# New instruction orders for all five engines in an attention and mixture-of-experts kernel, up to its tenth projection

## The chip, the cores and the metric

The kernel runs on one core of one Trainium2 chip. The metric is the time of one execution on the device, in microseconds (us), as the median of several runs. A core has a matrix engine (PE), a vector engine (DVE), a scalar engine (ACT), GpSimd (POOL) and a queue engine (SP) that here issues transfers only. Each engine works through its own list of instructions in order and meets the others only at semaphores.

## The reference, cut to what matters

```python
x = x + cross_attention(layernorm(x), ctx, ctx)     # x 2x256x128, ctx 2x512x128
    # qk = q @ k.T, times a per-key factor from four rows of q; softmax; @ v
x = x + ffn(layernorm(x))
    # res = x; n = layernorm(x)*g1+be1; x = res + n + (n @ mix_w + mix_b)
    # res = x; n = layernorm(x)*g2+be2
    # probs = softmax(n @ router_w); the two largest of 8 are kept, not renormalised
    # h = silu(n @ w1[e] + b1[e]); y = h @ w2[e] + b2[e]   # every expert, every token
    # x = res + sum_e combine[t, e] * y[t, e]              # F = 512, D = 128, E = 8
```

All is float32, and all eight experts are computed for all 512 tokens.

## The kernel before, in words

**Tiling.** The 512 tokens are four tiles of 128, numbered 0 to 3. Tiles 0 and 1 are batch 0, tiles 2 and 3 batch 1. The order of work among them is 1, 0, 3, 2. A hidden layer is 8 experts times 4 chunks of 128, so chunks 0 to 31. To keep float32 precision every large product is three passes in a faster format: the weights and the activations are each split in a high part (a cast, w1h, w2h, hidh) and a low part (the difference, w1l, w2l, hidl), and `three_passes` (L1048, L1049, L1052) multiplies high by high, low by high, and high by low.

**Front part.** Keys are scaled (`scale_key`), turned on PE (`turn_key`) and copied out of PSUM by ACT (`keys_turned`); queries go through `make_query`, `turn_query` and `query_turned`. For each tile follow `scores` (PE), `row_max` and `scale_max` (DVE), `softmax` (ACT), `turn_probs` (PE), `probs_turned` (a copy), `attend` (PE), `attended` (DVE), the statistics of the first norm (`x1_stats`, `aggregate1`, `variance1` on DVE, `rstd1_of` on POOL), `turn_x1`, `x1_turned`, `mix`, then `make_zb`, `make_x2`, the statistics of the second norm (`x2_stats`, `aggregate2`, `variance2` on DVE, `rstd2_of` on POOL), and `make_u2` (L734 on DVE, L500 on ACT). `turn_u2` turns two tiles into a batch's half; `n2_high` and `n2_turned` write it as a high part and in full, and `n2_low` (L756) makes the low part. u2 shares its buffer with the queries and is shown as qn.

**Expert part.** Chunks 0 to 4 are computed half by half (`early_high` L1035 and L1036, `early_low` L1041), so that batch 0 can start before batch 1 is there; `logits` (L1027) makes the router's product. From chunk 5 on `hidden(n)` does all tokens in three passes. `silu` (L570, ACT) activates a chunk, `high_part` (L577, ACT; for chunks 0 and 1 L880 on DVE) casts it, `low_part` (L886, DVE) makes the low part, and `project(n)` multiplies it with w2 in three passes. In the loop at the end of PE's list hidden(n) and project(n-6) alternate. `project_last` (L1091) does the last expert, whose output goes out token by token.

**The router.** `route_top`, then `route_largest`, `route_pick` and `route_weights` on DVE make the weights of the experts; PE turns them (`turn_weights`, L1099), DVE copies them (`route_turned`, L874), SP writes them out and spreads them over all partitions; `weigh(e)` (L897) multiplies an expert's sum with them and POOL adds it up (L424).

**What sets the order.** Five lists written out by hand, one for each engine. Hidden chunks take five PSUM banks in turn, so hidden(n) waits until low_part of the chunk before it in that bank is done:

```python
if n >= MORE:                      # MORE = 7, FC = 4, H_BANKS = 5
    pe.wait_ge(hidl_ready, n - MORE + 1 if n < MORE + FC else n - H_BANKS + 1)
```

The weights' high parts (`first_high(e)` L463 on ACT and L605 on DVE, `second_high(e)` L467 and L609) and their low parts on POOL (`first_low(e)` L365, `second_low(e)` L369) are dealt out among the same lists. `keep_warm` (L954) issues products whose result nobody reads.

Of the kernel before, what the change touches and what calls it, by code (L numbers as in the profile page):

```python
# [13 lines left out]
P = 128  # L14
# [5 lines left out]
def xattn_moe_kernel(nc: bass.Bass, x, ctx_kv, g1, be1, mix_w, mix_b, g2, be2, router_w, w1, b1, w2, b2, out):  # L20
# [22 lines left out]
    ROUTE_AT = 2  # L43
    ROUTE_TURNED_AT = 6
# [15 lines left out]
    with ExitStack() as stack:  # L60
# [8 lines left out]
        scale_ps, const_ps, prep_ps = bank[5], bank[1], bank[3]  # L69
        kT_ps = [bank[4], bank[6]]  # L70
        qT_ps = [bank[3], bank[0], bank[5], bank[7]]
        score_ps = [bank[4], bank[2], bank[1], bank[0]]
        pT_ps = [(bank[5], bank[7]), (bank[3], bank[6]), (bank[0], bank[4]), (bank[7], bank[5])]
        attn_ps = [bank[4], bank[2], bank[7], bank[6]]
        x1T_ps = [bank[2], bank[6], bank[1], bank[5]]
        mix_ps = [bank[3], bank[1], bank[6], bank[4]]
# [115 lines left out]
        qn_by_pool = sem("qn_by_pool")  # L192
        qn_made = [(qn_by_dve, [1, 2]), (qn_by_pool, [0, 3])]
        q_tp_by_pe = sem("q_tp_by_pe")
        q_tp_made = [(q_tp_by_pe, [0, 1, 2, 3])]
# [25 lines left out]
        x1s_made = [(x1s_by_act, [2, 0, 3, 1])]  # L221
        pT_tp_by_pe = sem("pT_tp_by_pe")
        pT_tp_made = [(pT_tp_by_pe, [(1, 0), (1, 1), (0, 0), (0, 1), (3, 1), (3, 0), (2, 0), (2, 1)])]
# [3 lines left out]
        kvs_made = [(kvs_by_dve, [(0, 2), (1, 1), (1, 3)]), (kvs_by_act, [(0, 1), (0, 0), (0, 3), (1, 0)]), (kvs_by_pool, [(1, 2)])]  # L227
        qT_by_dve = sem("qT_by_dve")
        qT_by_act = sem("qT_by_act")
        qT_made = [(qT_by_dve, [1]), (qT_by_act, [0, 2, 3])]  # L230
        pT_by_dve = sem("pT_by_dve")
        pT_by_act = sem("pT_by_act")
        pT_made = [(pT_by_dve, [(1, 1), (3, 1)]), (pT_by_act, [(1, 0), (0, 0), (0, 1), (3, 0), (2, 1), (2, 0)])]
        x1T_by_act = sem("x1T_by_act")
        x1T_made = [(x1T_by_act, [1, 0, 3, 2])]
# [88 lines left out]
        def _(pool):  # L324
# [51 lines left out]
            def make_query(i):  # L376
                pool.wait_ge(var0_ready[i // TB], 1)
                nc.gpsimd.tensor_scalar(qn[:, i], xs[:, i], meanvar[:, i, 0:1], None, ALU.subtract).then_inc(qn_by_pool, 1)
# [36 lines left out]
            for e in range(E - 2):  # L415
# [4 lines left out]
                if e:  # L420
                    pool.wait_ge(y_part_ready, e + 1)
                    if e > 1:
                        pool.wait_ge(acc_ready, e - 1)
                    nc.gpsimd.tensor_tensor(acc, acc if e > 1 else y_part[:, 0], y_part[:, e % 2],  # L424
                                            ALU.add).then_inc(acc_ready, 1)

        @block.scalar
        def _(act):
# [49 lines left out]
            def spread_be1():  # L478
                act.wait_ge(const_ready, 1)
                nc.scalar.activation(be1_wide[:], ident[:], ACT.Identity, bias=const_cols[:, BE1], scale=0.0).then_inc(be1_ready, 1)  # L480

# [35 lines left out]
            scale_turned()  # L517
            scale_key(0, 1)
            scale_key(0, 0)
            scale_key(0, 3)  # L520
            scale_key(1, 0)
            keys_turned(0)
            query_turned(0)
            keys_turned(1)
            constants_turned()
            spread_be1()
# [689 lines left out]
```

## Time and profile before

| what | us |
|---|---|
| median of 3 runs | 77.45 |
| the three runs | 77.45, 75.75, 77.73 |
| the profiled execution, its whole time | 75.85 |
| its span, first to last instruction | 74.0 |

The rest of the whole time, 1.85 us, lies before the first and after the last instruction. Busy time in the profile is the time in which an engine executes; a gap that a semaphore ended is put down to the instruction that released it. In the timeline an instruction's own duration is a little longer than the step to the next one, as neighbours overlap at their ends.

### The profile page before, as it was taken

To read this page: it belongs to the slowest core of one execution; us is meant where nothing else is said; L and a number is where in the kernel's file an instruction comes from. 1 tells how busy PE (TensorE), PEld (TensorE's weight loads), DVE (VectorE), ACT (ScalarE), POOL (GpSimd) and SP (SyncE) were. 2 spreads that over 40 slices of the span, in tenths; PEclk is the share of its full clock that TensorE was granted. 3 is DMA by queue.
4 is the path that set the end of the run, shared out by engine and by line. 5 is a ranking of instruction groups with operands and counts; after the bars stand their busy time and mean duration, and the time that the engine had idled before them with its cause. 6 is when DMAs were issued, how large, how long until landed. Compare 5 with 4: busy or idle time off the path is not lost.

```text
span 74.0 us, 1242 instructions
## 1 busy us (share of the span) xinstructions
PE 69.0 (93%) x355; PEld 53.2 (72%) x356; DVE 54.1 (73%) x166; ACT 53.2 (72%) x111; POOL 38.8 (52%) x47
## 2 busy tenths in 40 slices
PE   5999999999788799999899999999999999999970
PEld 2266547999356797888488888888788788789960
DVE  1376489799999649899996886989876476804580
ACT  3466669969987496999999978878887887630000
POOL 5409738483759289980677580009919307490000
PEclk9999999999999999999999999999999999999999
DMA  0877799999920000000002997000000000000013
GB/s 3 242 193 194 142 351 314 319 338 334 325 78 0 0 0 0 0 0 0 0 9 105 338 272 261 24 0 0 4 0 0 0 0 0 0 9 4 0 33 109
DMA packets 9267, 7.41 MB, mean 100 GB/s; under 512 B 728, under 2 KB 7340, under 8 KB 9260
## 3 DMA queue, kind: packets, MB, share of 16 engines
q1 hardware_dynamic: 8444, 6.93, 31.3%
q10 hardware_dynamic: 816, 0.39, 1.8%
q8 instruction: 3, 0.05, 0.3%
q14 instruction: 4, 0.03, 0.1%
HBM read 7.04 MB, written 0.28 MB: 99 GB/s over the span
## 4 chain that ended last, share of the span: by engine, by line
PE 61%; DVE 20%; ACT 5%; POOL 4%; issue 4%; DMA 2%; POOLq 0%; DVEq 0%
PE bank L1048 14%; PE bank L1049 14%; PE bank L1052 14%; PE bank L958 6%; PE bank L1091 5%; PE bank L982 5%; DVE hidl L886 4%; POOL rstd L346 2%; DMA xrows<-in_x_dram 2%; PE bank L954 2%; DVE qn L734 2%; POOL rstd L350 2%; ACT bank L570 2%; DVE x L691 1%; DVE x L716 1%
## 5 line engine op out<-in xcount | busy, mean ns | idle before, releaser
L886 DVE TENSOR_TENSOR hidl<-bank,hidh 128x512 fp32r<-128x512 f32 x28 | 19.0, 685 | 6.1 <-ACT hidh L577 5.9
L570 ACT ACTIVATE bank<-bank,const_cols 128x512 f32<-128x512 f32 x28 | 19.1, 689 | 3.2 <-PE bank L1052 3.2
L577 ACT CAST hidh<-bank 128x512 fp32r<-128x512 f32 x26 | 16.2, 624 | 0.0
L365 POOL TENSOR_TENSOR w1l<-w1s,w1h 128x512 fp32r<-128x512 f32 x8 | 10.7, 1339 | 5.5 <-DVE w1h L605 3.6
L424 POOL TENSOR_TENSOR pT<-pT 128x512 f32<-128x512 f32 x5 | 6.5, 1304 | 12.0 <-DVE pT L897 11.8
L1049 PE MATMUL bank<-hidh,w2l 128*128 128x512 f32 x28 | 11.2, 399 | 0.0
L1048 PE MATMUL bank<-hidh,w2h 128*128 128x512 f32 x28 | 11.2, 399 | 0.0
L1052 PE MATMUL bank<-hidl,w2h 128*128 128x512 f32 x28 | 11.2, 398 | 0.0
L1048 PE MATMUL bank<-n2h,w1h 128*128 128x512 f32 x27 | 10.8, 400 | 0.2 <-DVE hidl L886 0.2
L1052 PE MATMUL bank<-n2l,w1h 128*128 128x512 f32 x27 | 10.7, 396 | 0.0
L1049 PE MATMUL bank<-n2h,w1l 128*128 128x512 f32 x27 | 10.7, 396 | 0.0
L369 POOL TENSOR_TENSOR w2l<-w2s,w2h 128x512 fp32r<-128x512 f32 x7 | 9.2, 1314 | 2.2 <-DVE weight L869 2.2
L954 PE MATMUL bank<-const-bfloat16-1.0 128*128 128x128 bf16 (+1 forms) x23 | 6.7, 405 | 0.8 <-PEq L1206 0.8
L897 DVE SCALAR_TENSOR_TENSOR pT<-bank,const_cols,weight_all 128x512 f32<-128x512 f32 x7 | 5.1, 742 | 3.1 <-PE bank L1052 3.1
L1048 PEld LDWEIGHTS bank<-hidh,w2h 128*128 128x128 f32 x28 | 5.3, 189 | 1.5 <-issue 0.3
L1048 PEld LDWEIGHTS bank<-n2h,w1h 128*128 128x128 f32 x27 | 5.1, 188 | 1.6 <-DVE hidl L886 0.4
L1052 PEld LDWEIGHTS bank<-hidl,w2h 128*128 128x128 f32 x28 | 5.3, 188 | 1.2
L1049 PEld LDWEIGHTS bank<-hidh,w2l 128*128 128x128 f32 x28 | 5.3, 189 | 1.2
L1052 PEld LDWEIGHTS bank<-n2l,w1h 128*128 128x128 f32 x27 | 5.1, 189 | 1.2
L1049 PEld LDWEIGHTS bank<-n2h,w1l 128*128 128x128 f32 x27 | 5.1, 188 | 1.2
L954 PEld LDWEIGHTS bank<-const-bfloat16-1.0 128*128 128x128 bf16 x24 | 3.0, 137 | 2.2 <-issue 2.1
L570 ACT ACTIVATE probs<-bank,const_cols 128x512 f32<-128x512 f32 x4 | 2.8, 689 | 1.9 <-PE bank L1052 1.9
(134 smaller groups left out, 130.3 us busy)
## 6 DMA issues: line engine op xcount, KB each, us to landing
w1s<-in_L_ffn_w_dram SPq DMA_DIRECT2D x8, 256.0 KB, 5.1
w2s<-in_L_ffn_w_dram SPq DMA_DIRECT2D x8, 256.0 KB, 5.4
weight_all<-weight_rows SPq DMA_DIRECT2D x7, 256.0 KB, 4.9
kv<-in_ctx_dram ACTq DMA_DIRECT2D x1, 256.0 KB, 3.0
xs<-in_x_dram SPq DMA_DIRECT2D x2, 128.0 KB, 3.2
kv<-in_ctx_dram SPq DMA_DIRECT2D x1, 256.0 KB, 3.8
out_dram<-result SPq DMA_DIRECT2D x2, 64.0 KB, 1.5
out_dram<-result ACTq DMA_DIRECT2D x2, 64.0 KB, 1.6
```

Source lines behind the costliest of these rows:

```text
L365: nc.gpsimd.tensor_tensor(w1l[:, e], w1s[:, e], w1h[:, e].bitcast(F32), ALU.subtract).then_inc(w1l_ready, 1)
L369: nc.gpsimd.tensor_tensor(w2l[:, e], w2s[:, e], w2h[:, e].bitcast(F32), ALU.subtract).then_inc(w2l_ready, 1)
L424: nc.gpsimd.tensor_tensor(acc, acc if e > 1 else y_part[:, 0], y_part[:, e % 2], ALU.add).then_inc(acc_ready, 1)
L570: nc.scalar.activation(activated(n), chunk_ps(n)[:], ACT.Silu, bias=const_cols[:, n:n + 1]).then_inc(hid_ready, 1)
L577: nc.scalar.copy(hidh[:, n % H_BUFS], activated(n)).then_inc(hidh_ready, 1)
L886: nc.vector.tensor_tensor(hidl[:, n % H_BUFS], activated(n), hidh[:, n % H_BUFS].bitcast(F32), ALU.subtract).then_inc(hidl_ready, 1)
L897: nc.vector.scalar_tensor_tensor(out=y_part[:, e % 2], in0=y_ps[e % Y_BANKS][:], scalar=const_cols[:, bias:bias + 1], in1=weight_all[:, e] ...
L954: nc.tensor.matmul(ps[:, 0:columns], ones[:, 0:P], ones[:, 0:columns], start=True, stop=True)
L958: return nc.tensor.transpose(dst[:, n * P:(n + 1) * P], src, ident[:])
L1048: nc.tensor.matmul(ps, high, moving_high, start=start, stop=False)
L1049: nc.tensor.matmul(ps, low, moving_high, start=False, stop=False)
L1052: return nc.tensor.matmul(ps, high, moving_low, start=False, stop=stop)
```

## The change

The four lists of ACT, DVE, POOL and PE are new up to the tenth projection (project(9)); the loops behind them go on as before, from chunk 16 (`LISTED_HIDDEN`), 12 (`LISTED_SILUS`) and 11 (`LISTED_LOWS`). SP's list of transfers is unchanged. With the order, some steps change engine: the queries are all made on DVE; query_turned(3), x1_turned(1), spread_be1, second_high(0) and second_high(3) go from ACT to DVE; first_high(0) and second_high(1) go to ACT (first_high(1) from ACT to DVE); first_high(4) and second_high(4), DVE's before too, stand in its written list; one of the four shifted(i) goes to POOL and the other three behind the first activations; the keys are dealt out anew. The router's steps stand split among low_part(0) to low_part(7). The PSUM banks of the front part are dealt out anew, and some keep_warm products are fewer. Maximum and bias of the exponential stay two instructions.

The core of the diff (the semaphore lists follow from the orders):

```diff
-            make_query(0)
-            scale_key(1, 2)
+            scale_key(0, 1)
+            scale_key(1, 0)
+            x_rstd(0)
             mix_and_one()
-            make_query(3)
-            x_rstd(0)
             x_rstd(1)
             first_low(0)
             first_low(1)
+            mix_constant()
             rstd1_of(1)
-            mix_constant()
             rstd1_of(0)
...
             rstd2_of(2)
             second_low(0)
-
-            pool.wait_ge(n2l_ready[B - 1], 1)
             first_low(2)
+            first_low(3)
+            shifted(0)
             second_low(1)
-            first_low(3)
             second_low(2)
-            for i in range(T):
-                residual(i)
-
             pool.wait_ge(weight_ready, 1)
             second_low(3)
+            residual(0)
+            first_low(4)
+            residual(1)
+            residual(2)
+            residual(3)
+            second_low(4)
...
+            scale_turned()
+            scale_key(0, 2)
+            keys_turned(0)
+            scale_key(1, 3)
+            constants_turned()
+            scale_key(1, 2)
+            query_turned(0)
+            first_high(0)
+            keys_turned(1)
+            softmax(1)
+            scale_mix()
+            query_turned(2)
+            softmax(0)
+            probs_turned(1, 1)
+            probs_turned(0, 1)
+            softmax(3)
+            probs_turned(0, 0)
+            be1_through_mix()
+            mix_weights()
+            softmax(2)
...
+            make_u2(1)
+            first_high(2)
+            n2_high(0)
+            n2_turned(0)
+            n2_turned(1)
+            silu(0)
+            silu(1)
+            router_silu()
+            silu(2)
+            high_part(2)
+            silu(3)
+            silu(4)
+            high_part(3)
+            silu(5)
+            high_part(4)
+            high_part(5)
+            second_high(1)
+            silu(6)
+            second_high(2)
+            silu(7)
+            high_part(6)
+            high_part(7)
+            silu(8)
+            high_part(8)
+            silu(9)
+            high_part(9)
+            shifted(1)
+            silu(10)
+            high_part(10)
+            silu(11)
+            shifted(3)
+            shifted(2)
...
-            shift1_of(1)
             aggregate2(2)
             variance2(2)
             n2_low(0)
             make_u2(3)
-            shift1_of(0)
             make_u2(2)
             n2_high(1)
             n2_low(1)
-            second_high(1)
...
+            shift1_of(1)
+            second_high(0)
+            route_top()
+            low_part(0)
+            route_inverse()
+            low_part(1)
+            low_part(2)
+            low_part(3)
+            route_gates()
+            route_largest()
+            first_high(4)
+            route_match()
+            low_part(4)
+            route_weights()
+            low_part(5)
+            low_part(6)
+            route_turned()
+            low_part(7)
+            second_high(3)
+            second_high(4)
+            low_part(8)
+            low_part(9)
+            low_part(10)
...
+            keep_warm(1, bank[5])
+            turn_x1(2)
             mix(3)
-            turn_x1(2)
-            keep_warm(2, bank[2])
+            mix(2)
             turn_u2(1)
-            mix(2)
...
+            hidden(5)
+            hidden(6)
+            hidden(7)
+            project(0)
+            project(1)
+            hidden(8)
+            project(2)
+            hidden(9)
+            hidden(10)
+            project(3)
+            project(4)
+            turn_weights()
+            project(5)
+            project(6)
+            hidden(11)
+            hidden(12)
+            project(7)
```

## Rows read from the trace of the kernel before

**Rows 1.** The page's head, its first part and the granted clock.

```profile
span 74.0 us, 1242 instructions
PE 69.0 (93%) x355; PEld 53.2 (72%) x356; DVE 54.1 (73%) x166; ACT 53.2 (72%) x111; POOL 38.8 (52%) x47
PEclk9999999999999999999999999999999999999999
```

**Rows 2.** Windows: length, then PE, PEld, DVE, ACT, POOL busy, clock.

```profile
44.00:67.00 23.00, 23.00 (x100) 18.50 (x99) 15.77 (x27) 17.55 (x30) 10.70 (x9) 1.00 0.09 31
```

**Rows 3.** Timeline of PE, 23 to 42 us: start, duration, instruction, [idle before].

```profile
23.45 0.38 PE L958 MATMUL bank<-ident,qn 128*128 128x128 f32 x2
24.60 0.44 PE L958 MATMUL bank<-ident,qn 128*128 128x128 f32 x2 [0.77 <-DVE qn L734]
...
27.99 0.39 PE L1048 MATMUL bank<-n2h,w1h 128*128 128x512 f32 x1
...
36.42 0.50 PE L1048 MATMUL bank<-n2h,w1h 128*128 128x512 f32 x1 [0.24 <-DVE hidl L886]
```

**Rows 4.** Timeline of DVE, 23 to 42 us.

```profile
23.25 1.29 DVE L734 TENSOR_SCALAR qn<-x,meanvar,rstd 128x128 f32<-128x128 f32 x1
...
35.09 1.28 DVE L886 TENSOR_TENSOR hidl<-bank,hidh 128x512 fp32r<-128x512 f32 x2
```

**Rows 5.** Timeline of POOL, 23 to 42 us.

```profile
23.19 1.27 POOL L369 TENSOR_TENSOR w2l<-w2s,w2h 128x512 fp32r<-128x512 f32 x1
```

**Rows 6.** Line L734: durations in ns, min/median/max.

```profile
L734 DVE TENSOR_SCALAR qn<-x,meanvar,rstd x3: 335/340/1290, 20.4 to 23.2; 128x128 f32<-128x128 f32 x3
```

**Rows 7.** Timelines of PE, ACT, DVE and POOL, 7 to 16 us.

```profile
7.75 1.02 PE L982 MATMUL bank<-kTs,qT 128*128 128x512 f32 x2
```

```profile
9.79 0.78 ACT L484 ACTIVATE probs<-bank,expbias,rstd 128x512 f32<-128x512 f32 x1 [0.40 <-DVE expbias L681]
```

```profile
8.81 0.69 DVE L675 TENSOR_REDUCE negmax<-bank 128x1 f32<-128x512 f32 x1 [0.97 <-PE bank L982]
...
13.66 0.35 DVE L691 SCALAR_TENSOR_TENSOR x<-bank,probrec,xs 128x128 f32<-128x128 f32 x1 [0.39 <-PE bank L1003]
...
14.73 0.34 DVE L691 SCALAR_TENSOR_TENSOR x<-bank,probrec,xs 128x128 f32<-128x128 f32 x1
```

```profile
14.90 0.69 POOL L346 TENSOR_TENSOR rstd<-var,minus_half 128x2 f32<-128x2 f32 x1 [1.03 <-DVE var L704]
```

**Rows 8.** The chain that ended last, before 67 us: start, us, what.

```profile
18.10 0.33 DVE x L716
...
67.60 1.78 PE bank L1091 x16
```

**Rows 9.** Timeline of ACT, 23 to 42 us.

```profile
25.54 0.61 ACT L467 CAST w2h<-w2s 128x512 fp32r<-128x512 f32 x1
...
26.35 0.61 ACT L463 CAST w1h<-w1s 128x512 fp32r<-128x512 f32 x1
...
32.73 0.70 ACT L570 ACTIVATE bank<-bank,const_cols 128x512 f32<-128x512 f32 x1
...
33.79 0.72 ACT L570 ACTIVATE bank<-bank,const_cols 128x512 f32<-128x512 f32 x1
```

**Rows 10.** Timeline of POOL and of DVE, 5 to 6 us.

```profile
5.67 0.68 POOL L378 TENSOR_SCALAR qn<-xs,meanvar 128x128 f32<-128x128 f32 x1 [2.12 <-DVE var L653]
```

```profile
5.68 0.27 DVE L657 TENSOR_SCALAR qn<-xs,meanvar 128x128 f32<-128x128 f32 x1
```

**Rows 11.** Timeline of DVE, 46 to 53 us.

```profile
46.24 0.42 DVE L605 CAST w1h<-w1s 128x512 fp32r<-128x512 f32 x1
...
51.89 0.91 DVE L605 CAST w1h<-w1s 128x512 fp32r<-128x512 f32 x1
```

**Rows 12.** The first transfer of w1, issued by SP, and the time until it landed.

```profile
5.16 0.42 SPq L293 DMA_DIRECT2D w1s<-in_L_ffn_w_dram  x1
...
DMA to landing us min/median/max: 2.7/2.7/2.7
```

More of the change, by code:

```diff
@@ L515, in shifted @@
                 nc.scalar.activation(x1s[:, i], x1[:, i], ACT.Identity, bias=shift1[:, i:i + 1]).then_inc(x1s_by_act, 1)
[L517 to L526, printed above, removed]
-            query_turned(2)
-            query_turned(3)
-            softmax(1)
-            softmax(0)
-            probs_turned(1, 0)
-            first_high(1)
-            probs_turned(0, 0)
-            probs_turned(0, 1)
-            softmax(3)
-            scale_mix()
-            softmax(2)
-            be1_through_mix()
-            x1_turned(1)
-            mix_weights()
-            probs_turned(3, 0)
-            probs_turned(2, 1)
-            x1_turned(0)
-            probs_turned(2, 0)
-            load_silu()
-            x1_turned(3)
-            first_high(2)
-            make_u2(1)
-            x1_turned(2)
-            second_high(0)
-            n2_high(0)
-            n2_turned(0)
-            second_high(3)
-            shifted(2)
-            shifted(0)
-            shifted(3)
-            n2_turned(1)
-            second_high(2)
-            shifted(1)
-            first_high(3)
             def router_silu():
@@ L911, in last_b2 @@
                                                in1=resid[:, i], op0=ALU.mult, op1=ALU.add).then_inc(resid_b2_ready, 1)
+            x_stats(0)
+            x_stats(1)
+            scale_key(0, 0)
+            scale_key(0, 3)
+            x_stats(3)
+            x_aggregate(0)
+            make_query(1)
+            x_stats(2)
+            x_aggregate(1)
+            query_turned(1)
+            make_query(0)
+            x_variances(0)
+            make_query(3)
+            scale_key(1, 1)
+            make_query(2)
@@ new lines, in _ @@
+            x_variances(1)
+            row_max(1)
+            scale_max(1)
+            query_turned(3)
+            row_max(0)
+            scale_max(0)
+            row_max(3)
+            probs_turned(1, 0)
+            recip_sum(1)
+            spread_be1()
+            scale_max(3)
+            row_max(2)
+            first_high(1)
+            attended(1)
+            scale_max(2)
+            x1_stats(1)
+            aggregate1(1)
+            variance1(1)
+            x1_turned(1)
+            recip_sum(0)
@@ new lines, in _ @@
+            attended(0)
+            x1_stats(0)
+            make_zb(1)
+            aggregate1(0)
+            make_x2(1)
+            variance1(0)
+            recip_sum(3)
+            x2_stats(1)
+            aggregate2(1)
+            recip_sum(2)
+            variance2(1)
+            attended(3)
+            make_zb(0)
+            x1_stats(3)
+            make_x2(0)
+            aggregate1(3)
+            x2_stats(0)
+            variance1(3)
+            attended(2)
+            aggregate2(0)
@@ new lines, in _ @@
+            x1_stats(2)
+            variance2(0)
+            shift2_of(1)
+            aggregate1(2)
+            make_zb(3)
+            variance1(2)
+            make_x2(3)
+            make_u2(0)
+            shift1_of(0)
+            x2_stats(3)
+            make_zb(2)
+            aggregate2(3)
+            make_x2(2)
+            variance2(3)
+            x2_stats(2)
+            aggregate2(2)
+            variance2(2)
+            n2_low(0)
+            make_u2(3)
+            make_u2(2)
@@ new lines, in _ @@
+            n2_high(1)
+            n2_low(1)
+            shift1_of(1)
[16 more added lines that the diff above has]
+            low_part(7)
```

246 lines of the change are left out of this document (90 added, 156 removed).

## The prediction

> **What bounds the kernel now.** I read the page first. PE is busy 93% of a span of 74.0 us, no other engine over 73%, and the granted clock is full in every slice [rows 1]. So only the places where PE does not work on products that count are worth anything, and the windows show where they are: from 44 to 67 us PE is busy all 23.00 us while DVE has 7 and ACT 5 us to spare [rows 2]. That stretch is PE's work alone, its order is hardly touched, and I leave it as it is. Then the timeline of PE. It has two parts. Before 27.99 us, where hidden(5) starts [rows 3], the span is the chain of attention, norms and mix, in which engines hand small steps to each other. From there to project_last at 67.60 us [rows 8] PE has 55 groups of three passes (hidden 5 to 31, project 0 to 27), in 39.61 us. So the time of the whole is: when hidden(5) starts, plus 55 groups, plus PE's waits among them, plus 6.4 us of tail, which the change does not touch.
>
> The price of a group: from hidden(11) at 36.42 us [rows 3] to 67.60 us are 44 groups in 31.18 us, 0.709 us each. The 11 groups ahead of them would be 7.80 us, but 36.42 - 27.99 is 8.43. The difference, 0.63 us, is the turning of the weights (some 0.13 us of PE) and 0.50 us of waiting.
>
> **Term one, the late u2.** Before 24.60 us PE idles 0.77 us for DVE's L734 [rows 3]. DVE's row says why: make_u2(2) takes 1.29 us [rows 4], where the median of this line is 0.34 us [rows 6]. It starts at 23.25 us, just after POOL's low part of w2 (second_low(0)), which runs from 23.19 for 1.27 us [rows 5], and it ends at 24.54, 0.08 us after that one. So make_u2(2) stood still while POOL worked. In the new lists second_low(0) is still behind rstd2_of(2) on POOL, but its input, second_high(0), has gone from ACT to DVE, where it stands behind make_u2(2), n2_high(1), n2_low(1) and shift1_of(1). POOL thus can't start it beside make_u2(2). The step falls to 0.34 us, a gain of 0.95 us. What is late next: PE turns u2(3) at 23.45 and is through at some 23.66, u2(2) would be there at 23.59, so PE takes it at once and has the rest of batch 0's early products to do (seven passes, some 0.9 us) while ACT and DVE write batch 1's n2. I find no new wait there and take the whole 0.95; the bounds are 0.6 (another POOL step gets in) and 1.0.
>
> Dense work from the turned u2 to hidden(5) is the same, 3.39 us before: 7 half passes, 4 router products, 15 half passes. ACT is free earlier, as a cast of w2, one of w1 (some 0.5 us each, step to step) and a shift between them that stood ahead of silu(0) are gone [rows 9], but silu(0) waits for PE anyway then. I count nothing.
>
> **Term two, the front part.** I walked the new lists with the steps of the old rows. Scores of tile 1 no longer stand behind three keys of batch 1: PE can begin them at about 6.95 instead of 7.75 us [rows 7], and row_max(1), at 8.81 us with 0.97 us of idle ahead of it [rows 7], could begin near 8.0. ACT takes part of it back: first_high(0), 0.51 us, and keys_turned(1), 0.52 us, now stand between the last query and softmax(1), which begins at 9.3 instead of 9.79; attended(1) comes at about 13.05 instead of 13.66 us [rows 7]. But then the gain is held up at two points. POOL's first_low(1) now waits for a first_high(1) that DVE makes behind row_max(2), so it runs from 12.9 to 14.25 us, mix_constant stands next, and rstd1_of(1) begins at 14.75, where it began at 14.90 [rows 7]. And attend(0) now stands behind the mix's preparation and behind a probs_turned(0,0) which ACT makes after softmax(3), so attended(0) comes at 14.9, not 14.73 [rows 7]. From there DVE is the engine that is nearly full; it has lost probs_turned(3,1) (0.31 us) and pays some 0.2 us for steps that now directly follow what they need. I reach make_x2(0) at about 17.85 against 18.10 us [rows 8], and the list behind it is the same up to make_u2(2), one shift1_of in, one out. The gain of the front is 0.25 us. Bounds: -0.4 (the keys collide, below) and 0.8 (the 0.6 us of attended(1) survive).
>
> **Term three, PE's wait at hidden(11).** Before, hidden(11) waits for low_part(6), of which DVE's pair from 35.09 for 1.28 us ends at 36.37 [rows 4]; DVE came late as router steps in one block (0.6 to 1.0 us each) stood ahead. In the new list hidden(11) stands two groups later, and I get low_part(6) 1.1 us ahead of it. The other waits by the same walk (times after the moment at which u2 of batch 1 is turned, U; hidden(5) at U+2.8): low_part(0) at 3.8 for hidden(7) at 4.2; high_part(6) at 10.2 for project(6) at 11.4; POOL's second_low(1), which now needs ACT's second_high(1), at 9.4 for project(4) at 9.8, the narrowest of these. So the 0.50 us go, the turning of the weights stays. Bounds: 0 and 0.63.
>
> **Term four, a wait that comes.** ACT gives up 1.4 us ahead of silu(0) and takes second_high(1), second_high(2) and three shifted (some 1.9 us) in among silu(0) to silu(11). Its pair of silu and high_part steps every 1.06 us (32.73 to 33.79 [rows 9]) against PE's pair of groups of 1.42, so it catches up 0.36 us in a pair, but only from silu(12) on. I get low_part(11) at U+17.5 for hidden(16) at 17.7, and low_part(12), which stands behind first_high(5) and second_high(5) on DVE, at 19.3 for hidden(17) at 19.1. PE loses 0.2 us; bounds 0 and 0.9. The new order also puts high_part(2), (8), (9) and (10) directly behind the silu that they need. No row has this; I take 0.12 us each (0.70 for the silu's whole duration, not its step of 0.58), bounds 0 and 0.3, and have it in the numbers.
>
> **What a rule would change.** DVE is not held in every overlap. POOL's L378 runs from 5.67 for 0.68 us and DVE's L657 begins 0.01 us behind it and takes 0.27 us all the same [rows 10], while of L605 one takes 0.42 and one 0.91 us [rows 11]. The Trainium skill, page "SBUF — State Buffer", section "SBUF: two separate sides", says that DVE operations in a two-port mode, or with two SBUF inputs, and POOL's share a pair of ports as a lock: whoever starts first has it for the whole instruction, the other stands. By this rule L734 behind second_low(0) is explained; L657 would have been held too, and was not.
>
> What speaks against the change by the same mechanism, from rows: POOL's new scale_key(0,1) (0.67 us) starts with DVE's two scale_key of batch 0 at 4.57 us. If POOL holds DVE, all keys of batch 0 come 0.4 to 0.65 us later; and first_high(5) on DVE meets second_low(4), 1.27 us, on POOL, just ahead of hidden(17), and loses up to 0.5 us, as L605 did [rows 11].
>
> **The sum.** 0.95 + 0.25 + 0.50 - 0.20 = 1.5 us. The span falls from 74.0 to 72.5, the profiled execution from 75.85 to 74.35 us, by 2.0%. The three runs shown are 75.75, 77.45 and 77.73; the profiled one lies at the lowest, 1.6 us under their median. I can't tell from the profile at which level the next median falls, so I add half of the difference: 75.1 us.
>
> **Rivals.**
> - *Only the middle and the late u2, or only part of them* (20%): the front comes later, by the collision of keys or because first_high(0) waits for its weights (they land at 5.16 + 2.7 = 7.9 us [rows 12], 0.4 us ahead of the need). Term two is then -0.4: gain 0.85 us, 75.0 for the profiled one, 75.8 for the median. For it speaks that ACT and POOL lists have less slack in front of softmax(1); against it, that half of any delay there is absorbed at 14.75 us, where POOL sets the pace.
> - *The whole front gain survives* (14%): rstd1_of(1) and attended(0) aren't held as I think. Term two is 0.8: gain 2.05, 73.8 and 74.6.
> - *ACT's backlog starves PE* (10%), the slower side. The place is hidden(16) to hidden(20). If a high_part directly behind its silu costs 0.3 more and the collisions above add 0.5, the low parts 11 to 14 come some 1.7 us later than in my walk, and each hidden stands for them, until ACT's 0.36 us a pair have paid it back. It decides from the point where this wait exceeds the 1.7 us of the other terms; at a wait of 2.2 us the profiled execution is 76.35, the median 77.1 or, at the level of the two upper runs, 78. Against it: the margin of 1.1 us at hidden(11) must be eaten first.
> - *The clock falls* (2%), as fewer keep_warm products stand among the small steps. With PE at 1.2 instead of 2.4 GHz each group costs twice; already 3 us at that level cost 1.5 us, and nothing is gained. Rows of before have full clock through the 0.77 us gap [rows 1, 3], and my walk has no gap as long.
>
> **How the numbers follow.** My forecast has 54%, with its own range of 73.6 to 76.3 us for the median (the profiled one at 73.9 to 74.8, and the level of the runs on top). The rivals on the same side reach from 73.4 to 76.8, and 10% lie above 77. So 73.5 to 77.0. About 2% is what a measurement of this kernel can tell from no change. That line is at a gain of 1.5 us, in the middle of my forecast: half of its 54%, all of the 14%, a fifth of the 20%, and something for term one and three both at their upper ends make 48% for faster. Slower by over 2% is the backlog's or the clock's larger half, 6%. The remaining 46% is within 2%.
>
> **What would show it.** Right: L734 three times at about 0.34 us; PE with no gap of 0.77 us ahead of turn_u2(2); hidden(5) at 26.8 us; hidden(11) without a gap; softmax(1) at about 9.3 and attended(1) near 13.05 us, but attended(0) not earlier than 14.6; perhaps a short gap at hidden(17). Wrong: hidden(5) later than 27.3 us; POOL's rstd1_of(1) earlier than 14.4 us; any DVE cast of 0.9 us ahead of chunk 11; more than 0.5 us of idle on PE between hidden(5) and 67 us.

## The result and the profile after

| | before | after |
|---|---|---|
| median, us | 75.77 (11 runs, 75.44 to 77.73) | 75.29 (11 runs, 75.03 to 77.11) |
| profiled execution, us | 75.85 | 75.16 |
| its span, us | 74.0 | 73.4 |

The ratio after to before is 0.9946, 95% interval 0.9922 to 0.9971: the new lists are 0.4 us faster, which is within 2%. Ratios here leave disturbed runs out; the profiled executions of two experiments (e5 and e7) were such runs, so of those only durations and distances within the profile are used, not the span.

The page of after, its head, busy times and granted clock, to be laid beside [rows 1]:

```profile
span 73.4 us, 1237 instructions
PE 67.9 (93%) x353; PEld 52.9 (72%) x354; DVE 55.6 (76%) x171; ACT 51.4 (70%) x106; POOL 38.8 (53%) x47
PE   5998999999579999999599999999999999999970
PEclk9999999999999999999999999999999999999999
```

PE has two dips left, in slices 11 to 12 and in slice 20 (some 35 to 37 us). In slice 20 the digit was 8 in the row of before and is 5 now:

```profile
PE   5999999999788799999899999999999999999970
```

DVE is busy 1.5 us longer than before, with only five instructions more. The timeline of PE in after, at the places of [rows 3]:

```profile
23.44 0.64 PE L999 MATMUL bank<-ident,qn 128*128 128x128 f32 x4
...
27.13 0.40 PE L1089 MATMUL bank<-n2h,w1h 128*128 128x512 f32 x1
...
34.59 0.39 PE L1093 MATMUL bank<-hidl,w2h 128*128 128x512 f32 x1
35.75 0.27 PE L1140 MATMUL bank<-ident,weight 128*32 128x128 f32 x1 [0.77 <-DVE hidl L836]
...
37.26 0.40 PE L1089 MATMUL bank<-n2h,w1h 128*128 128x512 f32 x1
```

All four products that turn u2 of batch 1 (two for each tile) now stand in one row without a gap, where before 0.77 us of idle parted the last two. hidden(5) starts at 27.13 instead of 27.99 us. hidden(11) at 37.26 has no gap in front. But turn_weights (L1140) has one, which [rows 3] do not have: from the last product at 34.59, whose step is 0.23 us, PE stands 0.93 us. The chain of waits in after says what the time went to (start, length, engine, tile and line):

```profile
33.07 0.09 DVE gate_sum L813
33.16 0.60 DVE picked L814
33.76 0.02 issue
33.78 0.19 DVE gate_rec L817
33.97 0.02 issue
34.00 1.01 DVE weight L819
35.00 0.61 DVE hidl L836
35.62 0.14 issue
35.75 0.27 PE bank L1140
```

turn_weights waits for the weights and also for low_part(5), which stands behind them on DVE. Two small router steps of route_weights, on 32 numbers per partition, are long: L814 takes 0.67 us in DVE's timeline (0.60 of it on the chain), L819 1.01 us. The same steps took 0.18 and 0.19 us before. POOL's timeline in after shows who works beside them:

```profile
32.40 2.55 POOL L371 TENSOR_TENSOR w2l<-w2s,w2h 128x512 fp32r<-128x512 f32 x2 [2.28 <-ACT w2h L469]
```

That is second_low(1) and second_low(2), from 32.40 to 34.95 us. POOL had idled 2.28 us for ACT's second_high(1), so they start just when DVE comes to route_weights. DVE's L819 ends at 35.01, 0.06 us behind them. In the kernel before POOL stood at the wait for weight_ready at that time.

One time and two distances from each profile serve as the ledger from here on. The time at which a front starts differs by up to 0.4 us between profiles of kernels with the same lists there (attended(1) at 13.66 us in before, 13.23 in e1: DVE's first statistics of x wait for their transfer until 4.16 us in one and begin at 3.88 in the other), so distances, not times, are compared. All in us; "groups" is hidden(5) to project_last, the 55 groups with their waits, to the start of project_last on the chain of waits, as the prediction reads it.

| kernel | attended(1) | to hidden(5) | groups | ratio to before, 95% |
|---|---|---|---|---|
| before | 13.66 | 14.33 | 39.61 | 1 |
| after | 13.08 | 14.05 | 39.78 | 0.9946 [0.9922, 0.9971] |
| e1 | 13.23 | 13.39 | 40.23 | 0.9960 [0.9936, 0.9984] |
| e2 | 13.22 | 14.05 | 39.06 | 0.9853 [0.9828, 0.9877] |
| e3 | 13.10 | 14.06 | 39.53 | 0.9910 [0.9880, 0.9939] |
| e4 | 13.34 | 14.06 | 38.78 | 0.9839 [0.9822, 0.9857] |
| e6 | 12.90 | 14.05 | 38.81 | 0.9806 [0.9760, 0.9853] |
| e7 | 15.29 | 13.39 | 39.33 | 0.9837 [0.9811, 0.9862] |
| e9 | 13.35 | 14.05 | 38.81 | 0.9816 [0.9776, 0.9856] |
| e10 | 12.93 | 13.88 | 38.80 | 0.9786 [0.9751, 0.9821] |
| e11 | 13.05 | 13.82 | 38.76 | 0.9753 [0.9707, 0.9798] |
| e12 | 13.28 | 13.81 | 38.77 | 0.9763 [0.9717, 0.9810] |

After against before, in the two profiled executions: attended(1) 0.58 earlier, the way to hidden(5) 0.28 shorter, the groups 0.17 longer; 0.69 us in all, as the whole times have it (75.85 - 75.16). The ratio of many runs gives 0.41 us; the front's start is the part that differs between executions. The ledger can be held against the ratios. In the two kernels with old lists the two distances alone give the gain: 0.94 - 0.62 = 0.32 us in e1, where the ratio gives 0.30, and 0.94 + 0.28 = 1.22 in e7, where it gives 1.23. In the kernels with the new lists the ratio gives some 0.3 us more than the distances (0.1 to 0.5), which is how much earlier attended(1) comes there.

### The profile page after: what moved, and what is told of

It is laid out like the page before. It is cut to its first block, busy times and chain, and to the rows that moved or that the text cites. A ratio compares the mean times of both kernels' runs of the same rounds, so it can differ in the third digit from the quotient of the medians.

```text
span 73.4 us, 1237 instructions
## 1 busy us (share of the span) xinstructions
PE 67.9 (93%) x353; PEld 52.9 (72%) x354; DVE 55.6 (76%) x171; ACT 51.4 (70%) x106; POOL 38.8 (53%) x47
## 4 chain that ended last, share of the span: by engine, by line
PE 68%; DVE 14%; ACT 7%; issue 4%; DMA 2%; POOL 2%; DVEq 0%; POOLq 0%
PE bank L1089 14%; PE bank L1090 14%; PE bank L1093 14%; PE bank L999 5%; PE bank L1023 5%; PE bank L1132 5%; ACT bank L523 4%; PE bank L1044 3%; DVE hidl L836 3%; DMA xrows<-in_x_dram 2%; ACT hidh L530 2%; PE bank L1076 1%; DVE weight L819 1%; PE bank L995 1%; PE bank L1082 1%
## 5 line engine op out<-in xcount | busy, mean ns | idle before, releaser
L530 ACT CAST hidh<-bank 128x512 fp32r<-128x512 f32 x26 | 15.5, 610 | 0.1
L995 PE MATMUL bank<-const-bfloat16-1.0 128*128 128x128 bf16 (+1 forms) x21 | 5.9, 404 | 0.8 <-PEq L1266 0.8
L1044 PE MATMUL bank<-kv,pT 128*128 128x128 f32 x32 | 4.4, 280 | 0.0
L1023 PE MATMUL bank<-kTs,qT 128*128 128x512 f32 x8 | 4.2, 612 | 0.2 <-ACT kTs L453 0.2
```

The lines of the kernel that those rows point to most:

```text
L530: nc.scalar.copy(hidh[:, n % H_BUFS], activated(n)).then_inc(hidh_ready, 1)
L995: nc.tensor.matmul(ps[:, 0:columns], ones[:, 0:P], ones[:, 0:columns], start=True, stop=True)
L1023: nc.tensor.matmul(score_ps[i][:], qT[:, i * P:(i + 1) * P], kTs[:, i // TB], start=True, stop=True).then_inc(score_by_pe, 1)
L1044: last = nc.tensor.matmul(attn_ps[i][:, 0:D], pT[:, i, j * P:(j + 1) * P], kv[:, i // TB, j], start=(j == 0), stop=(j == KC - 1))
```

## The experiments

The theory after the result was: the change gains the late u2 (term one) and hidden(11)'s wait (term three), and gives the second back because POOL's second_low(1) and (2) hold two router steps. The rivals: the loss sits with ACT's new order, or the 0.4 us are simply all that term one is worth because the front became slower.

**e1_before_low_later: term one alone.** In the kernel before, second_low(0) waits until batch 1's n2 is there. No other list is touched.

```diff
-            second_low(0)
-
             pool.wait_ge(n2l_ready[B - 1], 1)
+            second_low(0)
             first_low(2)
```

> The kernel before, with one thing changed: POOL makes the low part of w2 of expert 0 behind its wait for batch 1's n2l, no longer in front of it. Theory (POOL's long step held DVE's make_u2(2)): L734 three times at 0.34 us, hidden(5) at 27.05 instead of 27.99 us. What is then left of the 0.95 us depends on the router: all of POOL's steps behind come some 0.9 us later against DVE's, so its low parts and residuals now run beside the router's copy and two-input steps; where one is held for a whole POOL step, PE's wait at hidden(11) grows by up to 0.9 us. Span 73.1 with no such hold, up to 73.9 with one. Rival (the 1.29 us were the step's own, or came from rstd2): nothing changes ahead of hidden(5), span 74.0.

make_u2(2) took 0.35 us, and from attended(1) to hidden(5) it was 13.39 us instead of 14.33, 0.94 less: term one at its full size. The run as a whole gained only 0.3 us. DVE in e1, then PE:

```profile
30.41 0.93 DVE L850 COPY wanted<-top 128x8 f32<-128x8 f32 x1
```

```profile
35.17 0.27 PE L1098 MATMUL bank<-ident,weight 128*32 128x128 f32 x1 [0.34 <-DVE hidl L885]
35.68 0.50 PE L1047 MATMUL bank<-n2h,w1h 128*128 128x512 f32 x1 [0.24 <-DVE hidl L885]
```

As in after, a tiny router step (a copy of 8 numbers, 0.17 us alone) was held, this time by second_low(2), which POOL ran from 30.01 for 1.30 us. Two gaps on PE followed and the groups took 40.23 us, 0.62 more than before. Moving a POOL step out of one DVE step's way had put it, or the ones behind it, in another's.

**e2_w2low2_after_weights: one POOL step of after moved.**

```diff
             second_low(1)
-            second_low(2)
             pool.wait_ge(weight_ready, 1)
+            second_low(2)
             second_low(3)
```

> The changed kernel, with one thing changed: POOL's low part of w2 of expert 2 stands behind its wait for the router's weights, not in front. Theory (what the middle lost is two router steps of DVE held by POOL's long steps, L814 for 0.49 us and L819 for 0.82 us over their normal 0.18): L819 falls to 0.19 us, L814 stays at some 0.67, the weights are ready 0.8 us earlier, PE's gap ahead of turn_weights falls from 0.93 to 0.1 to 0.2 us, span 72.6 to 72.7. Rival (ACT's backlog makes low_part(5) late whatever POOL does): the gap stays above 0.6 us, span 73.2 to 73.4.

DVE and PE in e2:

```profile
33.21 0.68 DVE L814 SCALAR_TENSOR_TENSOR picked<-below_rest,gate 128x32 f32<-128x32 f32 x1
...
34.14 0.19 DVE L819 TENSOR_TENSOR weight<-picked,gate_rec 128x32 f32<-128x32 f32 x1
```

```profile
35.08 0.27 PE L1140 MATMUL bank<-ident,weight 128*32 128x128 f32 x1
```

L814, beside the one POOL step left, is still held, L819 is free, and PE has no gap. The groups shrink by 0.72 us (39.78 to 39.06), and the ratio falls by 0.0093, which is 0.70 us. So moving one POOL step behind a wait is worth more than all that the change had brought.

**e3_casts_in_act_gap: ACT's order alone.** ACT makes second_high(1) and second_high(2) in the 2 us in which it waits for u2 of batch 1, so POOL's low parts come earlier; POOL's list is as in after.

```diff
             n2_turned(0)
+            second_high(1)
+            second_high(2)
             n2_turned(1)
...
             high_part(5)
-            second_high(1)
             silu(6)
-            second_high(2)
```

> The changed kernel, with ACT's casts of w2 of experts 1 and 2 moved from among the activations into its idle 2 us ahead of n2_turned(1). Theory of the backlog: ACT's load in the middle falls by 1.04 us, the high parts from chunk 6 on come 1 us earlier, the gap at turn_weights goes, span 72.5. Theory of the held steps: POOL now makes these low parts from 30.1 to 32.7 us, where DVE has the copy of the two largest, the cast of w1 of expert 4 and the router's matching; the hold moves there (0.9 to 1.3 us on one of the copies), and the gap at turn_weights stays at 0.7 to 1.0 us, span 73.2 to 73.6.

The hold moved with the POOL steps, as the theory of a place, not of an amount, has it. POOL and DVE in e3:

```profile
30.11 2.54 POOL L371 TENSOR_TENSOR w2l<-w2s,w2h 128x512 fp32r<-128x512 f32 x2
```

```profile
30.91 0.53 DVE L804 TENSOR_TENSOR gate<-silu_below,above_rec 128x32 f32<-128x32 f32 x1
...
31.77 0.91 DVE L796 COPY wanted<-top 128x8 f32<-128x8 f32 x1
```

Now gate and wanted are held, for 0.34 and 0.74 us more than alone, and PE still has 0.34 us of idle at turn_weights. The groups take 39.53 us, a third of the way to e2. The theory of the held steps had asked for 0.7 to 1.0 us at turn_weights, so it had the place right and the size too large.

**e4_casts_early_pool_clear: POOL out of the router's way altogether.** e3, and on POOL:

```diff
             first_low(3)
-            shifted(0)
             second_low(1)
-            second_low(2)
             pool.wait_ge(weight_ready, 1)
+            shifted(0)
+            second_low(2)
             second_low(3)
```

> As the one before, and POOL has only one of the two low parts ahead of the router's weights, at 29.5 to 30.8 us beside low parts of DVE that read PSUM; shifted(0) and the other low part come behind the weights. Theory of the held steps: no router step is held, weights ready at some 32.9 us, turn_weights without a gap or with one of at most 0.2 us, span 72.4 to 72.6, and the fastest of the four. Theory of the backlog alone: the same time as the one before, 72.5. Rival (shifted and residuals now too late for the end): over 73.

Both steps of route_weights in e4, DVE:

```profile
33.35 0.18 DVE L814 SCALAR_TENSOR_TENSOR picked<-below_rest,gate 128x32 f32<-128x32 f32 x1
33.56 0.18 DVE L817 RECIPROCAL gate_rec<-gate_sum 128x4 f32<-128x4 f32 x1
33.78 0.19 DVE L819 TENSOR_TENSOR weight<-picked,gate_rec 128x32 f32<-128x32 f32 x1
```

The groups take 38.78 us, 1.00 less than in after, and DVE is busy 54.4 us instead of 55.6 with the same 171 instructions: 1.2 us of DVE's busy time in after was standing. The ratio is 0.9839.

**e7_before_pool_clear: the same for the kernel before.** The old lists on all engines but POOL, which is moved twice:

```diff
-            second_low(0)
-
             pool.wait_ge(n2l_ready[B - 1], 1)
+            second_low(0)
             first_low(2)
             second_low(1)
+            pool.wait_ge(weight_ready, 1)
             first_low(3)
             second_low(2)
             for i in range(T):
                 residual(i)

-            pool.wait_ge(weight_ready, 1)
             second_low(3)
```

> The kernel before, with POOL's list alone changed: the low part of w2 of expert 0 behind the wait for n2l, and the low parts of expert 3's w1 and of expert 2's w2 and the residuals behind the wait for the router's weights. Theory (all that counts in this change is which steps of POOL run beside which steps of DVE): no step of DVE ahead of chunk 7 is held, hidden(5) 0.95 us earlier, the wanted copy back at 0.17 us, the wait at hidden(11) no longer than before (0.5 us): 1.0 to 1.2 us faster than before, 74.6 to 74.8. Rival (the rest of the new order is needed): 75.0 or more.

In e7 DVE's wanted takes 0.17 us, and route_weights:

```profile
34.89 0.18 DVE L863 SCALAR_TENSOR_TENSOR picked<-below_rest,gate 128x32 f32<-128x32 f32 x1
...
35.31 0.19 DVE L868 TENSOR_TENSOR weight<-picked,gate_rec 128x32 f32<-128x32 f32 x1
```

0.9837, the same as e4's 0.9839. This is the run that says most: with POOL out of the way, the old lists of ACT, DVE and PE and the new ones (with e3's two casts moved) are equally fast, to some 0.2 us. The new ones do the groups in 38.78 us against 39.33, 0.55 better, and lose about as much ahead of hidden(5): 14.06 against 13.39 from attended(1), of which part is only that attended(1) comes earlier. It also shows that not all of the wait at hidden(11) in the kernel before was DVE's order: there wanted took 0.51 us (from 31.77, beside POOL's residuals from 31.37), and the groups 0.28 us more than in e7.

**e8_ports: the hold by itself.** This kernel computes nothing of the reference: its output is a copy of x. It pairs each of ten DVE steps with each of four POOL steps, POOL's started some 0.35 us ahead, and times each DVE step alone too.

> Computes nothing of the reference: it leaves all of it out and copies x to the output. For each pair of a POOL step (none; subtraction of 128x512, two inputs; scalar addition on 128x512, one input; power on 128x2, two inputs; fill of 128x512, no input) and a DVE step (10 kinds), POOL starts on a signal and the DVE step begins some 0.3 us later. If DVE steps with two SBUF inputs and copies or scalar steps from SBUF to SBUF are held, and others not: with POOL's subtraction these 4 kinds (copy_8, tt_ss_32, stt_ss_128, ts_s_128) take 0.8 to 1.1 us, the kinds that read PSUM and the reduction their normal time. If POOL's power holds too, the same kinds take up to 0.5 us longer beside it. Rival (any DVE step that reads SBUF is held): reduce, recip and bn_stats grow as well.

Four of the DVE steps beside POOL's 128x512 subtraction, then two of the same copies beside other POOL steps (e8, DVE), then two POOL rows:

```profile
16.88 0.95 DVE L89 COPY o_copy<-da 128x8 f32<-128x8 f32 x1
18.82 0.96 DVE L91 TENSOR_TENSOR o_tt_ss<-da,db 128x32 f32<-128x32 f32 x1
20.75 0.69 DVE L93 TENSOR_TENSOR o_tt_ps<-bank,db 128x512 f32<-128x512 f32 x1
22.69 0.35 DVE L95 SCALAR_TENSOR_TENSOR o_stt_ps<-bank,da,db 128x128 f32<-128x128 f32 x1
...
36.32 0.31 DVE L89 COPY o_copy<-da 128x8 f32<-128x8 f32 x1
...
58.05 0.17 DVE L89 COPY o_copy<-da 128x8 f32<-128x8 f32 x1
```

```profile
18.47 1.26 POOL L65 TENSOR_TENSOR pc<-pa,pb 128x512 f32<-128x512 f32 x1 [0.67 <-DVE fill L84]
...
36.00 1.50 POOL L67 TENSOR_SCALAR pc<-pa 128x512 f32<-128x512 f32 x1 [0.70 <-DVE fill L84]
```

All durations in ns:

| DVE step | alone | POOL 128x512, two inputs (1262) | POOL 128x512, one input (1490) | POOL power 128x2 (690) | POOL fill (524) |
|---|---|---|---|---|---|
| copy 8, SBUF | 170 | 947 | 311 | 170 | 178 |
| two SBUF tensors, 32 | 191 | 960 | 317 | 191 | 191 |
| two SBUF tensors and a scalar, 128 | 352 | 1059 | 417 | 351 | 352 |
| one SBUF tensor, two scalars, 128 | 345 | 996 | 352 | 346 | 345 |
| PSUM and SBUF, 512 | 691 | 691 | 691 | 691 | 691 |
| PSUM, SBUF and a scalar, 128 | 351 | 351 | 351 | 351 | 351 |
| PSUM and two scalars, 128 | 409 | 409 | 409 | 409 | 409 |
| reciprocal, sum, statistics, SBUF | 353, 186, 294 | the same | the same | the same (the sum began 0.01 us behind it) | the same |

So the hold is a matter of kinds on both sides. On DVE: copies, and steps on SBUF tensors alone, not those with a PSUM input, as low_part, attended and make_x2 have, and not sums, reciprocals and statistics. On POOL: the step with two SBUF inputs, as the low parts have, held DVE to its end; a one-input step of even greater length added at most 0.14 us, and rstd's power nothing.

The timing of e8 sets a limit to what the last three columns say. The fill had only some 0.14 us left when DVE's step began (72.36 us, the fill's end 72.50), so a hold to its end would hardly show: that column leaves it open whether a fill holds. The power had 0.34 to 0.38 us left and held nothing in them. Beside the one-input step DVE began 0.32 to 0.34 us behind POOL, and never earlier. Each held step ended some way behind POOL's two-input step, 0.03 us (the copy) to 0.15 us (the two tensors and a scalar). With the same tails taken off, all four kinds come free 0.60 to 0.61 us after the one-input step's start. An estimate from these rows is therefore that this step holds DVE too, but for its first 0.6 of 1.49 us; a DVE step that starts with it would then stand longer than 0.14 us.

**e5_rstd1_before_const: POOL's other end.** The prediction had attended(0) and rstd1_of(1) set by POOL's mix_constant.

```diff
+            rstd1_of(1)
             mix_constant()
-            rstd1_of(1)
             rstd1_of(0)
```

> The changed kernel, with POOL's mix_constant and rstd1_of(1) exchanged, as they stood before the change. In the changed kernel attended(0) (L712) begins at 15.32 us though its product was there at 14.82 and its wait had passed at 14.88; POOL's rstd1_of(1) ends at 15.35. Theory (DVE is held by that step of POOL): rstd1_of(1) now runs from about 14.3 to 15.0 us, attended(0) begins within 0.05 us of its end or, if mix_constant (two inputs of 128x128) holds as well, at 15.45; make_x2(0) at 17.85 in the first case, and a gain of 0.2 us. Rival (something else than POOL delays it): attended(0) stays at 0.5 us after its product, at 15.3, with POOL's step ended before, and the time is that of the changed kernel, 75.3.

0.9954 [0.9928, 0.9980], no different from after. The next thing on the chain, attended(0), did not move with POOL: it starts 2.25 us behind attended(1) in e5 (17.53 and 15.28) and 2.24 in after.

**e6_all_together: e4 with e5's exchange.**

> The fastest kernel so far (casts of w2 in ACT's gap, POOL clear of the router) with the exchange of mix_constant and rstd1_of(1) as well. If that exchange frees attended(0): 0.2 us under that kernel, 74.25. If not: the same 74.45.

0.9806, with an interval that holds e4's value. Its rows on POOL and DVE show what is odd here:

```profile
14.20 0.69 POOL L348 TENSOR_TENSOR rstd<-var,minus_half 128x2 f32<-128x2 f32 x1
14.85 0.46 POOL L376 TENSOR_TENSOR mix_const<-be_mixed,mixb 128x128 f32<-128x128 f32 x1
```

```profile
15.14 0.35 DVE L712 SCALAR_TENSOR_TENSOR x<-bank,probrec,xs 128x128 f32<-128x128 f32 x1 [0.76 <-PE bank L1044]
```

rstd1_of(1) now comes 1.30 us behind attended(1) instead of 1.57, and attended(0) still stands 2.24 us behind attended(1), with 0.76 us of idle. In after the chain shows why:

```profile
13.81 1.01 PE bank L1044 x8
14.82 0.03 issue
14.85 0.02 DVEq L711
14.88 0.45 issue
15.32 0.36 DVE x L712
```

The product that attended(0) waits for is done at 14.82, the wait passes at 14.87, and only 0.45 us later does DVE begin. The profile records nothing in between that DVE would wait for. This pause is in after and in e2 to e6, and not in before.

**e9_mix1_first: is the product's record wrong?** The rival for the pause was that attended(0)'s product really ends later than its modelled end, as PE has other work queued. e9 is e6 with other work behind it:

```diff
+            mix(1)
             turn_probs(3, 0)
             turn_probs(3, 1)
-            mix(1)
```

> The kernel with all together, and on PE mix(1) ahead of the turning of tile 3's probabilities. In five profiles attended(0) began 0.50 us after the last product of attend(0), to within 0.01 us, whatever POOL did, and thus at a fixed place in PE's stream: behind the first product of mix(1). If what PE does behind attend(0) delays it (the mix or the turns), the 0.50 us change: with mix(1) first it begins at 0.1 to 0.3 us after its product, and make_x2(0) and the time gain 0.2 us. Rival (something of DVE's own step): still 0.50 us.

attended(0) is 2.24 us behind attended(1) as ever, 0.50 us behind its product, and the pause is 0.45 us: the rival falls. The time is 0.9816, that of e6.

**e10_wait_order: the waits.** attended(i) waits for the reciprocal of the sums and for the product; e10 is e6 with the two in the other order (in `attended`, the wait for the product now comes first).

```diff
-                wait_step(("recip", i))
                 dve.wait_ge(*made(attn_made, i))
+                wait_step(("recip", i))
```

> The kernel with all together, with the two waits of attended in the other order (product first, reciprocal second). If the delay of 0.45 us between the passed wait and the step is one of how DVE takes its two waits, it goes or changes: 0.1 us, 0.2 us faster. Rival (PE's stream): 0.50 us as before, the same time.

DVE in e10:

```profile
14.99 0.35 DVE L712 SCALAR_TENSOR_TENSOR x<-bank,probrec,xs 128x128 f32<-128x128 f32 x1 [0.51 <-PE bank L1044]
```

attended(0) is 2.06 us behind attended(1), and 0.25 us behind the end of its product (14.74) instead of 0.50. So about half of the pause goes when two waits change places, with no work changed on any engine. The ratio, 0.9786, is not apart from e6's and e9's.

**e11_shift3 and e12_shift8: the place in DVE's list.** The theory here is that the pause belongs to a place in DVE's list of instructions and not to attended(0). Both are e10 with nothing but 3, or 8, tiny fills of a spare tile at the start of DVE's list, where DVE waits anyway:

```diff
+            for i in range(3):
+                nc.vector.memset(spare[:, i:i + 1], 0.0)
```

> The kernel with the waits in the other order, and three tiny fills more on DVE at the start, where DVE idles for 1 us anyway; nothing else changes but the place of every later DVE instruction in its list. In six profiles of this family the second attended began 0.45 us after the event instruction ahead of it, whichever semaphore that event was for and whatever PE and POOL did, and no other DVE step shows such a lag. Theory (the place in the instruction list counts, a pause in taking instructions): with three more instructions the pause sits at another instruction, attended(0) begins 0.06 us after its product, 0.2 to 0.25 us earlier, span 71.9; with as few as three it may still hit. Rival (it belongs to this step of the work, wherever it stands): the lag of 0.45 us behind the event stays at attended(0), the same time, 74.05.

> The same with eight tiny fills instead of three. Theory of the place: no lag over 0.2 us at attended(0), 73.8; the pause may show at another step that is about eight instructions ahead of it in the list, such as attended(1) or the statistics behind it. Rival: the lag of 0.45 us stays at attended(0), 74.05.

DVE in e11:

```profile
14.89 0.35 DVE L715 SCALAR_TENSOR_TENSOR x<-bank,probrec,xs 128x128 f32<-128x128 f32 x1 [0.28 <-PE bank L1047]
```

attended(0) starts 1.84 us behind attended(1) in both, 0.02 us behind its product, and between 13 and 20 us no other step of DVE has idle time ahead of it in the timeline. Of the 0.40 us against e9, 0.23 reach hidden(5). The medians are 73.87 and 74.18 us, 0.9753 and 0.9763; e11 is the fastest kernel of the study, and 1.9 us faster than before. Among e6, e9, e10, e11 and e12 the differences in time lie within each other's intervals: that the pause goes is shown by the rows, and what it is worth is the ledger's reading alone.

## Why the prediction was right and wrong

**Term one was right in mechanism and size.** make_u2 on DVE takes 0.34 us all three times, there is no gap before turn_u2(2), and e1 puts its worth at 0.94 us (predicted 0.95). The prediction asked for hidden(5) at 26.8 us if right and past 27.3 if wrong; it came at 27.13, between the two.

**Term two was mis-sized: +0.25 foretold, -0.1 by the two profiles, about -0.4 by the ratios.** The walk was right as far as attended(1): softmax(1) at 9.21 (9.3 foretold), attended(1) at 13.08 (13.05), rstd1_of(1) at 14.65 (14.75), held there by mix_constant's place as foretold. The step that failed is attended(0) at 14.9: it came at 15.32, by the pause of 0.45 us, which no row of before shows. In the two profiles make_x2(0) stands still (18.09 against 18.10), and hidden(5) comes 0.86 us earlier, of which term one is 0.95. By the ratios it is less: after's 0.41 us is term one's 0.95, less 0.17 us in the groups, and the missing 0.37 is what the front lost. The ledger has it as 0.66 us more from attended(1) to hidden(5) (14.05 against e1's 13.39), with an attended(1) only some 0.3 us earlier. That the pause is a good part of it follows from e11's 0.23 us; the rest is attended(0) no longer following attended(1) by 1.07 us as before [rows 7], since the scores behind it did not come earlier with it. That part the prediction had.

**Term three failed by a mechanism that it had in its hands.** The wait at hidden(11) went, as foretold, and low_part(6) ended 1.05 us ahead of it (36.21 and 37.26 us). But "the turning of the weights stays" took that step without a wait, and the walk's list of waits does not have it: the router's steps in front of it were taken at the durations that they have alone. Two of them stood for 0.49 and 0.82 us beside POOL, and PE waited 0.93 us at turn_weights. That is the prediction's own sign of being wrong, more than 0.5 us of idle on PE between hidden(5) and 67 us. The walk even named POOL's second_low(1) as the narrowest case, and looked at when it would be ready for PE, not at what it would do to DVE meanwhile. +0.50 foretold; the groups became 0.17 us longer. By e4, without the holds, the groups are 0.83 us shorter (39.61 - 38.78), more than the upper bound of 0.63. The price of a group was a little too high: e4 does its first 13 groups and the turning in 9.20 us, 0.70 each and not 0.709, so more of before's time had been waiting; 0.28 us of it was a hold too (e7).

That a DVE step which starts behind a long POOL step ends with it was in the prediction, for make_u2(2), for the keys and for first_high(5). The keys' collision was small: DVE's two scale_key of batch 0 take 0.60 us beside POOL's in after, where two side by side took 0.48 us before. The last came nearly as foretold: it was second_high(5), the next step, that took 1.52 us (from 42.02, beside POOL's low part from 41.72 for 1.54). The Trainium skill, page "SBUF — State Buffer", section "SBUF: two separate sides", says that the pair of ports is locked by whoever starts first, for the whole instruction, when DVE's step runs in a two-port mode, or has two SBUF inputs while POOL's step reads SBUF. The runs agree on DVE's kinds and on POOL's two-input step (170 ns became 947). They differ for two others that read SBUF: beside POOL's one-input step of 1490 ns, which had started 0.32 us earlier, the copy was free long before the end and took 0.14 us more only, and the power on 128x2 held nothing in its second half. Here the measurement decides. What the prediction left as a contradiction, L657 free beside L378 [rows 10], remains open in part: L378 has one input, but L657 began 0.01 us behind it, and e8 has no start as early.

**Term four was the smallest, and right in sign.** PE's loss is at hidden(17), the place that was named, one first pass of 0.32 us instead of 0.23 (from 44.21 us); some 0.1 us for the 0.2 foretold. ACT's backlog never reached PE, and that rival falls, as does the one of the clock, which is full in every slice.

**The sum.** Foretold 1.5 us; measured 0.69 in the profiled executions and 0.4 by the ratio. Term one's 0.95 came, term two was 0.3 us off by the profiles and 0.6 by the ratios, terms three and four together 0.5 (+0.30 foretold, -0.17 measured), and these went the same way. The rival nearest to what came is the first, only part of the terms with a front later by 0.4 us, but not for its reasons: softmax(1) at 9.21 shows that neither the keys' 0.12 us nor first_high(0) made it late. A change within 2% had been given 46%, against 48% for faster. That the median of 75.29 us lies so close to the 75.1 named is luck in part: before's median, with more runs, is 75.77 and not the 77.45 shown: half of that difference had been added for the level of the runs, and that made up for terms that were too large.

## What to carry to other kernels

When two engines share a resource, list every overlap of the two kinds of step that collide, in the new order, not only the ones that hurt in the old trace: a tiny DVE copy behind a 1.3 us POOL step costs as much as a cast, and if it stands in front of something PE waits for, it costs the whole. The cheapest cure is a wait on the engine that has time: POOL, busy 52%, held until the router is through, brought 1.2 us in the old lists (e7), three times what the new ones brought. Take a large reordering apart and measure its parts against the old lists: with POOL out of the way in both, the new lists (e4) were no faster than the old ones with e7's two moves.

## What the hardware showed that was not expected

- Of POOL's four steps only the 128x512 one that reads two SBUF tensors held DVE to its end (170 to 947 ns for a copy of 8 numbers). One that reads one tensor added at most 0.14 us (170 to 311 ns, 191 to 317 ns) to steps that began 0.32 to 0.34 us behind it, which fits a hold of its first 0.6 us (an estimate from e8's rows) in a length of 1490 ns. A power on 128x2 added nothing from 0.35 us after its start on. Whether a fill holds, e8 can't say.
- DVE steps with a PSUM input, and sums, reciprocals and statistics from SBUF, were never held (691, 351, 409, 353, 186 and 294 ns, alone and beside POOL). A held step shows in the profile as a longer instruction, not as idle time: in e8 it ended 26 to 147 ns after POOL's.
- DVE stood 0.45 us behind a wait that had passed, 0.50 us behind the end of the product, at one place in its list, in seven kernels (after, e2 to e6, e9), whatever POOL (e5) or PE (e9) did beside it. With e10's order of waits it was 0.25 us behind the product, and with 3 or 8 instructions more ahead of it 0.02 us (e11, e12). That speaks for the place in the list. What it is stays open: the runs show no other engine's step that it goes with, the fills were not tried without e10's exchange, and other PSUM banks for attended(0) were not tried.
